# Graph attention in steps: the rows weighed by VectorE alone, fewer waits, no stop inside a gather

### Which function is being tuned?

```python
def _gat_layer(h_in, W, a_s, a_d, b, src, dst, n):
    h = (h_in @ W).reshape(n, Hh, Cc)
    alpha_s = jnp.sum(h * a_s, axis=-1)
    alpha_d = jnp.sum(h * a_d, axis=-1)
    e = jax.nn.leaky_relu(alpha_s[src] + alpha_d[dst], 0.2)
    m = jax.lax.stop_gradient(jax.ops.segment_max(e, dst, num_segments=n))
    ex = jnp.exp(e - m[dst])
    alpha = ex / jax.ops.segment_sum(ex, dst, num_segments=n)[dst]
    out = jax.ops.segment_sum(h[src] * alpha[:, :, None], dst, num_segments=n)
    return out.reshape(n, Hh * Cc) + b
...
h = gelu(_gat_layer(x, W0, ...)); h = gelu(_gat_layer(h, W1, ...))
...
h = jnp.maximum(_layernorm(x, axis=-1), 0.0)
x = x + _L0_gnn_ref(h, edge_index, ...)
```

### What does the change do?

Four things. (1) VectorE weighs all 14 slots, in three parts of 5, 5 and 4; ScalarE's `weigh_last` is gone, and TensorE sums the last part ahead of `carries_back`. (2) VectorE makes `old_part`, one instruction at the start of `node_totals`, and `own_part`, one in `node_means`, in place of ScalarE's four and four. (3) 28 waits of VectorE, 16 of TensorE, eight of ScalarE and one of SyncE (for the marks) are left out; for some of them an earlier wait on the same engine, or the step's order, stands in (a few go with the work that moved). (4) GpSimd's wait after the seventh gather is gone.

```diff
-    PARTS = [(0, 4), (4, 7), (7, 10), (10, SLOTS)]
-    DVE_PARTS = 3
+    PARTS = [(0, 5), (5, 10), (10, SLOTS)]
...
@@ SyncE
-                        sp.wait_ge(s["carry_ready"], t.done(4))
-                        nc.sync.sem_inc(loads_begun, 1)
                         sp.dma_start(mark[u][:].rearrange("h k g -> h (k g)"), marks[bass.ds(chunk, 1), :].broadcast_to([H, 4 * P])
...
@@ GpSimd
                         for j in range(SLOTS):
-                            if j == SLOTS // 2:
-
-                                pool.wait_ge(s["landed"][u], t.i * (16 * SLOTS) + 16 * (SLOTS // 2))
-                                nc.gpsimd.sem_inc(gathers_begun, 1)
                             nc.gpsimd.indirect_dma_start(
...
@@ ScalarE
-            def weigh_last(t):
-                t0, t1 = PARTS[DVE_PARTS]
-                act.wait_ge(s["wcol_ready"], t.done(0))
-                for j in range(t0, t1):
-                    for h in range(H):
-                        last = nc.scalar.activation(G4[t.u][:, j, h, 0:C], G4[t.u][:, j, h, 0:C], ACT.Copy,
-                                                    scale=G4[t.u][:, j, h, C:C + 1])
-                last.then_inc(s["act_weighted"], 1)
...
             def shares(t):
                 act.wait_ge(s["node_d_ready"], t.done(0))
                 nc.scalar.activation(share[:], node_d[:], ACT.Exp).then_inc(s["share_ready"], 1)
-                act.wait_ge(s["share_ready"], t.done(0))
-                act.wait_ge(s["old_done"], t.done(0))
-                act.wait_ge(s["total_ready"], t.done(1))
-                for h in range(H):
-                    last = nc.scalar.activation(old_part[:, h, :], bank[5][:, h * HW:h * HW + C + 1], ACT.Copy, scale=share[:, 1, h:h + 1])
-                last.then_inc(s["old_part_ready"], 1)
-                act.wait_ge(s["summed_ready"], t.done(1))
-                for h in range(H):
-                    last = nc.scalar.activation(own_part[:, h, :], self_row[t.u][:, h * HW:h * HW + C], ACT.Copy, scale=share[:, 0, h:h + 1])
-                last.then_inc(s["own_part_ready"], 1)
...
@@ VectorE: waits ahead of L897, L911 and L947
-                dve.wait_ge(s["ahead_ready"], t.done(0))
                 dve.wait_ge(s["behind_ready"], t.done(0))
-                dve.wait_ge(s["known_ready"], t.done(1))
                 nc.vector.tensor_tensor(run_max[:], ahead[:], behind[:], ALU.max).then_inc(s["run_ready"], 1)
...
-                dve.wait_ge(s["a_ready"], t.done(0))
                 dve.wait_ge(s["b_ready"], t.done(0))
-                dve.wait_ge(s["carryT_done"], t.done(1))
...
-                dve.wait_ge(s["self_z_ready"], t.done(0))
-                dve.wait_ge(s["old_z_ready"], t.done(0))
                 dve.wait_ge(s["max_z_ready"], t.done(0))
-                dve.wait_ge(s["node_d_ready"], t.done(1))
...
@@ VectorE: waits ahead of L957 and L871
-                dve.wait_ge(s["of_node_ready"], t.done(1))
                 nc.vector.transpose(node_logit[:], bank[0][:, 0:SLOTS * SQ]).then_inc(s["adT_ready"], 1)
...
                 dve.wait_ge(s["landed"][t.u], t.landed(16 * SLOTS))
-                dve.wait_ge(s["pre_ready"], t.done(1))
...
@@ node_totals
+                old = bank[5][:, 0:ROW].rearrange("p (h c) -> p h c", h=H)
+                dve.wait_ge(s["share_ready"], t.done(0))
+                nc.vector.tensor_tensor(old_part[:], old[:, :, 0:C + 1], wide(share[:, 1], 2, C + 1), ALU.mult).then_inc(s["old_part_ready"], 1)
                 dve.wait_ge(s["old_part_ready"], t.done(0))
...
@@ node_means
                 nc.vector.tensor_tensor(weight[:], total[:, :, C], share[:, 0], ALU.add).then_inc(s["weight_ready"], 1)
+                nc.vector.tensor_tensor(own_part[:], self_row[t.u][:].rearrange("p (h c) -> p h c", h=H)[:, :, 0:C], wide(share[:, 0], 2, C), ALU.mult
+                                        ).then_inc(s["own_part_ready"], 1)
                 dve.wait_ge(s["own_part_ready"], t.done(0))
...
@@ TensorE
             def sum_up(t, part):
                 t0, t1 = PARTS[part]
-                if part == 0:
-                    pe.wait_ge(s["onehot_ready"], t.done(0))
-                    pe.wait_ge(s["total_ready"], t.done(2))
-                    pe.wait_ge(s["wmax_ready"], t.done(0))
-                    pe.wait_ge(s["wcol_ready"], t.done(0))
-                pe.wait_ge(s["act_weighted"] if part == DVE_PARTS else s["weighted"][part], t.done(0))
+                pe.wait_ge(s["weighted"][part], t.done(0))
...
                 if landed:
                     carries_back(landed)
-                if weighed:
-                    sum_up(weighed, 3)
```

More of the change, by code:

```diff
@@ L233, in two_layer_graph_attention @@
                      "carryT_done of_node_ready known_ready reach_ready reached_ready max_ready pre_ready logit_ready fall_ready "
-                     "w_ready wcol_ready wmax_ready act_weighted sum_done weight1_ready weightr_ready mmax_ready absent_ready emax_ready total_max_ready "
+                     "w_ready wcol_ready wmax_ready sum_done weight1_ready weightr_ready mmax_ready absent_ready emax_ready total_max_ready "
                      "self_z_ready old_z_ready max_z_ready node_l_ready node_d_ready no_old_ready old_max_ready least_max_ready share_ready old_part_ready own_part_ready "
@@ L238, in two_layer_graph_attention @@
         s = {n: sem(n) for n in step_sems}
-        s["weighted"] = [sem(f"weighted{k}") for k in range(DVE_PARTS)]
+        s["weighted"] = [sem(f"weighted{k}") for k in range(len(PARTS))]
         for n in "edge_landed mark_landed self_landed x2_landed landed".split():
@@ L600, in gelu @@
                 act.wait_ge(s["mean_ready"], t.done(0))
[L601 to L604, removed]
                 nc.scalar.activation(act_o[t.half][:], mean_o[:], ACT.Gelu).then_inc(s["act_ready"], 1)
@@ L629, in act_body @@
                     move_actT(stored_)
-                if weighed:
-                    weigh_last(weighed)
                 if stored_:
@@ L888, in one_hots_of_edges @@
                 dve.wait_ge(s["dloc_ready"], t.done(0))
-                dve.wait_ge(s["sum_done"], t.done(2))
                 nc.vector.tensor_tensor(onehot[t.half][:], wide(numbers, 1, SLOTS), wide(dloc[:], 2, P), ALU.is_equal
@@ L902, in scan_partitions @@
                 dve.wait_ge(s["rowT_done"], t.done(0))
-                dve.wait_ge(s["prior_ready"], t.done(0))
                 nc.vector.tensor_tensor_scan(runs[:, 1:P + 1], mark[t.u][:, M_A, :], bank[1][0:H, 0:P], runs[:, 0:1], ALU.add, ALU.max
@@ L949, in node_shares @@
                 dve.wait_ge(s["node_l_ready"], t.done(0))
-                dve.wait_ge(s["share_ready"], t.done(1))
                 nc.vector.tensor_tensor(node_d[:], node_l[:, 0:2], node_l[:, 2:3].broadcast_to([P, 2, H]), ALU.subtract).then_inc(s["node_d_ready"], 1)
@@ L963, in logits_of_edges @@
                 dve.wait_ge(s["of_node_ready"], t.done(0))
-                dve.wait_ge(s["run_ready"], t.done(0))
                 nc.vector.tensor_tensor(known[:], run_max[:, :, 0:SLOTS], of_node[:, 0], ALU.max).then_inc(s["known_ready"], 1)
@@ L974, in falls @@
                 dve.wait_ge(s["reached_ready"], t.done(0))
-                dve.wait_ge(s["known_ready"], t.done(0))
-                dve.wait_ge(s["wmax_ready"], t.done(1))
                 nc.vector.tensor_tensor(value[:, 1, :, 0:SLOTS], reached[:], known[:], ALU.max).then_inc(s["max_ready"], 1)
@@ L983, in falls @@
                 dve.wait_ge(s["logit_ready"], t.done(0))
-                dve.wait_ge(s["w_ready"], t.done(1))
                 nc.vector.tensor_tensor(fall[:], logit[:, 0], logit[:, 1], ALU.subtract).then_inc(s["fall_ready"], 1)
@@ L1000, in node_means @@
                 dve.wait_ge(s["inv_ready"], t.done(0))
-                dve.wait_ge(s["summed_ready"], t.done(0))
                 dve.wait_ge(s["act_ready"], t.done(1))
@@ L1027, in dve_body @@
                 if weighed:
-                    for nth in range(DVE_PARTS):
+                    for nth in range(len(PARTS)):
                         weigh(weighed, nth)
@@ L1126, in carries_back @@
                 pe.wait_ge(s["carry_ready"], t.done(0))
-                pe.wait_ge(s["reach_ready"], t.done(1))
                 nc.tensor.sem_inc(carries_begun, 1)
@@ L1142, in sum_up @@
                                             start=(j == 0), stop=(j == SLOTS - 1))
-                if part == DVE_PARTS:
+                if part == len(PARTS) - 1:
                     last.then_inc(s["sum_done"], 1)
             def hand_over(t):
-                pe.wait_ge(s["total_ready"], t.done(1))
                 pe.wait_ge(s["heir_ready"], t.done(1))
-                pe.wait_ge(s["old_part_ready"], t.done(1))
                 nc.tensor.matmul(bank[5][:, 0:ROW], heir[:], total[:].rearrange("p h c -> p (h c)"), start=True, stop=True
@@ L1156, in transpose_act @@
                     pe.wait_ge(s["act_ready"], t.done(0))
-                    pe.wait_ge(s["actT_copied"], t.done(1))
```

(1 more changed line is left out.)

19 lines of the change are left out of this document (removed).

### What does the profiler show before the change?

How to read it: one execution, slowest core, us unless ns; L and a number is a source line. 1 busy time by engine, 2 the same in 40 slices (tenths; PEclk the granted TensorE clock), 3 DMA queues, 4 the chain that set the end, 5 groups by cost and what they waited for, 6 DMA issues and landing times. The chain is left out here.

```text
span 4756.4 us, 62164 instructions
## 1 busy us (share of the span) xinstructions
PE 2759.3 (58%) x9786; PEld 1912.0 (40%) x9786; DVE 3545.3 (75%) x12391; ACT 2243.8 (47%) x7167; POOL 3051.3 (64%) x3188
## 2 busy tenths in 40 slices
PE   6556666666666666666645555555555555555555
PEld 5344444444444444444433333333333333333333
DVE  5577777777777777777756777777777777777777
ACT  4344444444444444444434444444444444444444
POOL 3366666666666666666636666666666666666664
PEclk9777777777777777777767777777777777777777
DMA  6444444444444444444434444444444444444443
GB/s 217 136 131 132 133 133 134 135 135 134 133 134 134 134 133 134 134 131 134 133 90 130 140 139 140 134 140 140 139 137 140 140 141 140 139 140 139 137 136 93
DMA packets 325450, 645.48 MB, mean 136 GB/s; under 512 B 97250, under 2 KB 194954, under 8 KB 325306
## 3 DMA queue, kind: packets, MB, share of 16 engines
q0 software_dynamic: 151008, 429.04, 32.5%
q1 hardware_dynamic: 128520, 171.76, 11.7%
q10 hardware_dynamic: 45890, 44.36, 2.7%
HBM read 597.18 MB, written 47.71 MB: 136 GB/s over the span
## 5 line engine op out<-in xcount | busy, mean ns | idle before, releaser
L496 POOL DMA_INDIRECT rows_all<-table,edge x3136 | 3011.4, 960 | 1653.9 <-issue 1056.8
L1141 PE MATMUL bank<-rows_all,onehot 128*128 128x264 f32 x6272 | 1916.2, 466 | 20.6 <-DVE rows_all L865 5.3
L1141 PEld LDWEIGHTS bank<-rows_all,onehot 128*128 128x128 f32 x6272 | 1427.1, 235 | 477.0 <-issue 180.6
L1122 PE MATMUL bank<-ident,ahead 128*4 128x128 f32 x224 | 82.8, 369 | 1474.8 <-DVE behind L881 1436.0
L567 ACT ACTIVATE rows_all<-rows_all 128x64 f32<-128x64 f32 x3584 | 877.9, 337 | 3.7
L865 DVE TENSOR_TENSOR rows_all<-rows_all,bank 128x768 f32<-128x768 f32 (+1 forms) x672 | 658.7, 1036 | 0.0
L1122 PEld LDWEIGHTS bank<-ident,ahead 128*4 128x4 f32 x224 | 18.4, 82 | 1546.3 <-DVE ahead L879 1160.0
L871 DVE COPY value<-rows_all 128x56 f32<-128x56 f32 x224 | 51.7, 231 | 713.5 <-DMA rows_all<-table,edge 713.5
L1151 PE MATMUL bank<-total,heir 128*128 128x264 f32 x448 | 272.1, 711 | 417.4 <-DVE total L990 409.5
L613 ACT ACTIVATE row<-bank 128x264 f32<-128x264 f32 x112 | 43.7, 390 | 898.5 <-PE bank L1167 898.5
L890 DVE TENSOR_TENSOR onehot<-bank,dloc 128x1792 f32<-128x1792 f32 x224 | 453.5, 2024 | 7.8
(11 more groups left out here) (170 smaller groups left out, 3660.6 us busy)
## 6 DMA issues: line engine op xcount, KB each, us to landing
dst_b<-dst_row SPq DMA_DIRECT2D x224, 448.0 KB, 3.9
rows_all<-table,edge POOLq DMA_INDIRECT x3136
self_row<-table SPq DMA_DIRECT2D x224, 132.0 KB
table<-row ACTq DMA_DIRECT2D x113, 132.0 KB
x_row<-in_x_dram SPq DMA_DIRECT2D x112, 128.0 KB, 2.1
out_dram<-y_out ACTq DMA_DIRECT2D x112, 128.0 KB
table<-row ACTq DMA_DIRECT2D x24, 528.0 KB, 3.6
xg<-in_x_dram SPq DMA_DIRECT2D x24, 512.0 KB, 3.4
```

Source lines behind the costliest of these rows:

```text
L496: nc.gpsimd.indirect_dma_start(out=G[u][:, j, :], out_offset=None, in_=table[L][0:N, :], in_offset=bass.IndirectOffsetOnAxis(ap=index[:, j ...
L1141: last = nc.tensor.matmul(bank[3 + t.half][:, 0:ROW], onehot[t.half][:, j, :], G[t.u][:, j, :], start=(j == 0), stop=(j == SLOTS - 1))
```

### How long did it take before?

| | |
|---|---|
| median of 3 runs | 4758.75 us (4757.11 to 4760.42) |
| profiled execution | 4758.43 us, span 4756.4 us |
| VectorE busy | 3545.3 us, 75% |
| GpSimd busy | 3051.3 us, 64% |
| TensorE matmul busy | 2759.3 us, 58% |
| ScalarE busy | 2243.8 us, 47% |
| granted TensorE clock, mean | 0.758 |

### What was expected?

GpSimd sets the pace at 19.96 and 20.06 us a step; afterwards VectorE narrowly does at 17.80 and 17.98. Over 112 steps a layer, 4.24 us saved makes 475: 4758 to 4283, less layer starts 4280 us, range 4245 to 4330.

### Did it help?

Change in run time: -10.1%.

The changed kernel takes 4277.41 us (median of 8 runs, 4275.29 to 4279.62) against 4758.21 for the kernel before in the same comparison: a ratio of 0.899, 95% interval 0.898 to 0.900. The profiled execution has a span of 4278.1 us, 478 less than before.

A forecast was written before the change was run, and what follows sets the result against it.

The forecast's parts named there:

- The stop is the bound, and it goes.: GpSimd's mid-step wait for its own DMAs, 2.62 us a step, becomes an ordinary 0.30 us gap and returns nowhere else.
- VectorE's added work, 1.94 us: VectorE, per step: weighing 1.05 us more, old_part 0.45 and own_part 0.44, hidden by nothing once VectorE decides.
- The waits, 0.29 us: VectorE's 28 dropped waits save 0.29 us a step, read from gaps at L897, L911 and L947.
- The sums' wait at VectorE: VectorE's wait at L922 for TensorE's sums shrinks from 1.44 to about 0.15 us in layer 0, vanishes in layer 1.
- Both lie above GpSimd's 17.64 and 17.75 ... GpSimd will wait at the step's start for TensorE's sums.: VectorE's steps of 17.80 and 17.98 us exceed GpSimd's, so VectorE becomes the bound, narrowly, and GpSimd waits.
- the meeting with VectorE: In GpSimd's sum: a gather after the stop can take 1.36 us against 0.95; this stretch was left in unchanged.
- The first rival: GpSimd stays the bound as dropped waits save 0.6 us or more a step: 4240 us, chance 0.15.
- L842 as what a gather meets: VectorE's L842 (0.66 us) starts just before the long gather and will go on meeting some gather; 0.4 us.
- the rival in which both engines hamper each other: VectorE and GpSimd, both over 98% busy, stretch each other once more per step: 18.4 us, 4370 us, chance 0.14.
- ScalarE: ScalarE loses 8.0 us of work a step, worth nothing by itself; its busy time falls by 1790 us.

The follow-up runs named there:

- experiment 1: The kernel before with only GpSimd's stop after the seventh gather taken out: 4298.07 us, ratio 0.9022.
- experiment 2: The changed kernel with GpSimd's stop put back: 4753.91 us, ratio 0.9983 to the kernel before.
- experiment 3: The changed kernel with all 28 dropped waits of VectorE put back: 4355.04 us, ratio 0.9146 to the kernel before.
- experiment 4: The kernel before without GpSimd's stop and without VectorE's 28 waits, ScalarE keeping its work: 4296.50 us, ratio 0.9021.
- experiment 7: The changed kernel with old_part and own_part made by ScalarE again, VectorE still weighing all rows: 4265.71 us, ratio 0.8959.
- experiment 5: The kernel before without the stop and VectorE's 28 waits, and with the compare's node number as a second operand in PSUM: 4237.45 us, ratio 0.8899.
- experiment 9: The kernel before without the stop and VectorE's 28 waits, and with own_part in PSUM instead of SBUF: 4273.82 us, ratio 0.8950.
- experiment 10: The kernel before without the stop and VectorE's 28 waits, with own_part and the compare's node number both in PSUM: 4196.09 us, ratio 0.8806.

### Why was the prediction right, and where it was not?

The time was right: 4280 forecast, 4277 measured, and the steps too, 17.80 and 17.98 us against 17.74 and 18.02. Point by point:

- **The stop is the bound, and it goes.** Right. Experiments 1 and 2 split the gain: 465 us with the stop alone, 8 us with all the rest alone. The removed wait came back nowhere.
- **VectorE's added work, 1.94 us.** The rows agree: weighing instructions of 1.479 and 1.215 us (1.48 and 1.21 foretold), old_part 0.420, own_part 0.406, gaps of 3.1/90 = 0.034 us. The sum instruction behind own_part grew by 0.02 (0.429 us, 0.406 before).
- **The waits, 0.29 us.** The mechanism was right and the size a little low: 0.33 us by experiment 3. The three gaps that had been read make 0.29 of it.
- **The sums' wait at VectorE.** 5.4/90 = 0.06 us in layer 0, where 0.15 was foretold, and none in layer 1. Right.
- **"Both lie above GpSimd's 17.64 and 17.75 ... GpSimd will wait at the step's start for TensorE's sums."** This step failed. GpSimd waits 2.1 us in 90 steps and is as full as VectorE. The sum for it, with nothing but the stop gone, gave 17.64 and 17.75, and experiment 1 showed 17.92 and 18.06. The term mis-sized was the meeting with VectorE, which I left as the trace of before had it (one gather of 1.36 us in some steps). Without the stop the gathers' length above 0.945 us comes to 0.4 and 0.6 us a step in experiment 1 and to 0.25 and 0.55 in the changed kernel (layers 0 and 1), while GpSimd's real least, 17.56, shows only when they are gone. The first rival, 4240 us with GpSimd as the bound, did not occur in any run of this code with a lighter VectorE: in experiments 1, 4 and 7 GpSimd is full at 17.7 to 18.1 us.
- **L842 as what a gather meets.** Only half of it. The two-operand instructions over 256 elements hold a gather back as well, and in the changed kernel it is they: the compare is the one that gets longer there, 0.818 and 0.839 us against 0.66. That is 0.15 us more a step on VectorE, and 0.17 in layer 1. The forecast did not have it.
- **Why the sum still came out.** In part by luck. Against those 0.15 to 0.17 us stands another term that the prediction did not have: an instruction that need not wait starts while the one before it still runs. L833 and L875, which no longer wait, so add 0.10 and 0.07 us less to VectorE's step than L871 and L922 did (worked out from the timelines of both kernels). Besides, the dropped waits were worth 0.04 us more than foretold, and layer 0's sum wait was 0.09 us smaller. So a part of the rival in which both engines hamper each other is in the result, and was made up for by terms that nobody had foretold.
- **ScalarE.** That it loses its work without effect held (experiments 2 and 7). Its fall in busy time did not: 1260 us, not 1790. I multiplied durations of instructions that overlap; the busy times of the three groups in the earlier trace rows, 372.3 + 101.4 + 88.3 over 94.7 steps, give 5.9 us a step and 1330 in all.

What stays open: why the changed kernel, with more work on VectorE, is 15 us faster than the stop alone. Both have GpSimd full, and layer 0 differs most (17.74 against 17.92 us). The rows say where it lies: its gathers there take 963 ns on average against 976, which is 0.18 us a step and 20 us in layer 0. Why they are held less is not shown. The phase is another (the twelfth gather is the long one, not the eighth), but the phase was not changed by itself in any run.

### What carries over to other kernels?

An engine that is "busy 64%" can be the bound: add its busy time and the idle time before its instructions that is issue or its own DMAs, and see whether they fill the stretch. When two engines end up within a few per cent of each other, ask not only which is slower but whether they hold each other up at a place that repeats in every step; then moving work off one brings next to nothing, and taking away the meeting (an operand in PSUM) does, or another phase between the two (layer 1 of experiment 5). Before you name the instruction that holds another engine, compare cases that begin at the same phase. Waits that another wait implies cost VectorE 0.03 to 0.06 us each at the three places where they stand beside the one that matters, and the other 21 next to nothing (0.33 - 0.29 = 0.04 us together).

### What did the runs show of the hardware?

- A gather of 0.95 us becomes 1.25 to 1.53 us when it begins within the carry or just ahead of a sum over 128 x 256 float32 elements with both operands in SBUF (0.41 us); with one operand of that sum in PSUM it stays at 0.94 to 0.96 us from 0.3 us into the carry on (experiments 4 and 9). A gather that begins 0.1 us ahead of the carry takes 0.945 us with that sum unchanged, and the sum keeps its 0.405 us (experiment 5, layer 1).
- The int16 compare of 0.66 us lengthens a gather that begins some 0.5 us ahead of it to 1.33 us (experiment 9). In the changed kernel it is the compare that is held, 0.87 us in most steps, while the gather keeps 0.95. With an operand in PSUM the compare takes 2.0 us and the gather 0.95 (experiment 10).
- The Trainium skill, "SBUF — State Buffer", section "Who interferes with whom", has it that a VectorE instruction with two SBUF inputs contends with a GpSimd instruction that reads SBUF, and that issue order decides who blocks. The traces agree that two SBUF inputs make the difference (1.31 to 1.36 us against 0.96 to 0.98 for gathers that begin within the carry) and that order matters; but where the gather comes first, 0.1 us ahead of the carry, neither it nor the sum gets longer.
- GpSimd issues gathers of 128 rows of 1056 bytes at 1.25 us each with no stop in 112 steps, and no queue was seen to fill.
- Two engines can stay in step: in the changed kernel's layer 1 the tenth gather is the long one in all 88 steps counted, and over them both engines take the same 18.04 us a step.
